# Moving two row sums and one adjacency product between the engines and stages of a fused graph and attention kernel

**Trace summary.** The page is one execution under the profiler, slowest core; times in us unless marked ns, Lnnn a source line. Parts: engine busy times, 40 slices in busy tenths (PEclk is TensorE's granted clock), DMA queues, the critical chain, the costliest instruction groups (busy, mean ns, idle before and its releaser), DMA issues.

```text
span 899.8 us, 15384 instructions
## 1 busy us (share of the span) xinstructions
PE 723.9 (80%) x5089; PEld 532.9 (59%) x5091; DVE 674.7 (75%) x2307; ACT 477.3 (53%) x707; POOL 236.8 (26%) x489
## 2 busy tenths in 40 slices
PE   4999999859999475999999886967779778775294
PEld 2455555418999442677777676744447577675153
DVE  6658677733444458898980879999899999996768
ACT  4777686214555244464653572849687577602141
POOL 3401330355666207100000241133151341500000
PEclk9999999788999678899999998978889898798588
DMA  8664000085877300000000000000000003001001
GB/s 160 99 100 76 25 19 7 26 205 152 231 226 218 118 0 1 1 1 1 2 1 1 1 2 1 2 1 1 0 1 2 1 2 94 1 2 30 0 4 44
DMA packets 47366, 41.93 MB, mean 47 GB/s; under 512 B 7376, under 2 KB 44112, under 8 KB 47280
## 3 DMA queue, kind: packets, MB, share of 16 engines
q1 hardware_dynamic: 29488, 19.95, 8.2%
q0 software_dynamic: 11456, 14.62, 7.9%
q10 hardware_dynamic: 6336, 6.32, 2.8%
HBM read 39.69 MB, written 9.57 MB: 55 GB/s over the span
## 4 chain that ended last, share of the span: by engine, by line
DVE 37%; PE 19%; issue 4%; ACT 3%; DVEq 1%; POOLq 0%; POOL 0%; ACTq 0%
DVE big L1519 6%; PE bank L1925 5%; PE bank L2021 4%; PE bank L2004 4%; DVE cand L1438 4%; DVE rm L1293 3%; DVE hacc L1433 2%; DVE big L1508 2%; DVE cand L1299 2%; DVE cand L1458 2%; DVE big L1505 2%; DVE top L1453 2%; ACT big L1768 1%; PE bank L1932 1%; PE bank L2185 1%
## 5 line engine op out<-in xcount | busy, mean ns | idle before, releaser
L2004 PE MATMUL bank<-ident,big 128*128 128x128 f32 x512 | 81.4, 311 | 34.7 <-DVEq L1551 25.6
L1768 ACT ACTIVATE big<-bank 128x512 f32<-128x512 f32 x128 | 70.4, 597 | 73.4 <-PE bank L2004 73.3
L2004 PEld LDWEIGHTS bank<-ident,big 128*128 128x128 f32 x512 | 63.0, 157 | 62.3 <-DVEq L1551 26.5
L1925 PE MATMUL bank<-kk,qq 64*128 64x512 f32 x256 | 79.9, 752 | 19.0 <-ACT big L1738 19.0
L1932 PE MATMUL bank<-parts,adjT 128*128 128x128 bf16 x1536 | 90.0, 221 | 3.4 <-DVE xnT L1388 3.4
L1932 PEld LDWEIGHTS bank<-parts,adjT 128*128 128x128 bf16 x1536 | 88.4, 99 | 6.0 <-DVE xnT L1388 3.8
L1738 ACT ACTIVATE big<-bank,negm 128x2048 f32<-128x2048 f32 x32 | 62.7, 1958 | 51.7 <-DVE fsc L1555 40.0
L1519 DVE SCALAR_TENSOR_TENSOR big<-big,st 128x2048 f32<-128x2048 f32 x32 | 75.2, 2388 | 5.0 <-PE bank L2004 5.0
L399 POOL DMA_INDIRECT ys_scratch<-big,parts x62 | 59.9, 966 | 33.3 <-ACT big L754 23.6
L844 PE MATMUL bank<-big,xn 128*128 128x512 f32 x128 | 62.2, 608 | 5.7 <-DVE big L546 5.7
L828 PE MATMUL bank<-xnT 128*128 128x512 f32 x128 | 62.8, 615 | 2.3 <-DVE xnT L535 2.3
(11 more groups left out here) (358 smaller groups left out, 1484.7 us busy)
## 6 DMA issues: line engine op xcount, KB each, us to landing
big<-in_L_ffn_w_dram SPq DMA_DIRECT2D x93, 128.0 KB
big<-in_adj_dram POOLq DMA_DIRECT2D x8, 512.0 KB, 7.7
big<-xs_scratch ACTq DMA_DIRECT2D x31, 132.0 KB
kk<-in_adj_dram POOLq DMA_DIRECT2D x4, 512.0 KB, 8.1
qq<-in_adj_dram POOLq DMA_DIRECT2D x4, 512.0 KB, 10.0
xs_scratch<-hacc SPq DMA_DIRECT2D x9, 132.0 KB
xs_scratch<-hacc ACTq DMA_DIRECT2D x8, 132.0 KB
res<-in_x_dram SPq DMA_DIRECT2D x4, 256.0 KB, 6.2
```

The lines of the kernel that those rows point to most:

```text
L1768: nc.scalar.activation(MT[:, 4 * q:4 * q + 4, s * P:(s + 1) * P], bank[:, 5 + q % 2, :].rearrange("p (j i) -> p j i", j=4), ACT.Copy).then ...
L1925: nc.tensor.matmul(bank[:, c, :], qq[lo:lo + DA, (g * G + s) * P:(g * G + s + 1) * P], kk[lo:lo + DA, c * CH:(c + 1) * CH], start=True, st ...
L2004: mm = nc.tensor.transpose(bank[:, 5 + q % 2, j * P:(j + 1) * P], mk[:, s, jt * P:(jt + 1) * P], ident[:, :])
```

**Old kernel.**

- measured, median of 3: 898.16 us (896.19 to 901.53)
- profiled execution, its own time: 901.53 us
- profiled execution, span: 899.8 us
- TensorE matmul busy (PE): 723.9 us, 80%
- VectorE busy (DVE): 674.7 us, 75%
- ScalarE busy (ACT): 477.3 us, 53%
- GpSimd busy (POOL): 236.8 us, 26%

**Task.**

```
x   : 2048 x 128 fp32, adj : 2048 x 2048 of 0 and 1, all in fp32
x = x + L0_gnn(layernorm(x), adj)      # softmax-like graph product
x = x + L0_ffn(layernorm(x))           # 16 experts, each row goes to its top 2; y = y_first + y_second
x = x + L1_gnn(layernorm(x), adj):
      R = (adj + I) / rowsum
      for n in range(2):
          A  = top_p_attention(Xa)     # 2048 x 2048 softmax, cut to its top 0.9, renormalised
          Xf = R @ Xf ; Xa = A @ Xa
          Z += Xf @ U1[n].T + Xa @ U2[n].T
      layernorm(X + Z) * g + b
x = x + L1_ffn(layernorm(x))           # 8 experts, one softmax for all rows
```

**Change tried.**

`take_rows` leaves the addition of the two expert results to TensorE for the chunks 2 and 3: two products with the identity add up in a PSUM bank, and VectorE adds that bank to `res`. They stand in TensorE's list behind the turned row sums. `rx_first(0)` moves from the start of the second pass into the first pass, right behind `flag_sum(0)`, and now writes bank 4; `take_w(0)` moves from the start of the second pass to the end of group 1 of the first. The waits move with them.

```diff
 def take_rows(c):
     ts = slice(c * TPC, (c + 1) * TPC)
-    dve.wait_ge(b_got[c], 32)
-    ch.link(nc.vector.tensor_tensor(yg[:, 0, ts, :], yg[:, 0, ts, :], yg[:, 1, ts, :], ALU.add))
-    ch.link(nc.vector.tensor_tensor(res[:, ts, :], res[:, ts, :], yg[:, 0, ts, :], ALU.add))
+    if c < 2:
+        dve.wait_ge(b_got[c], 32)
+        ch.link(nc.vector.tensor_tensor(yg[:, 0, ts, :], yg[:, 0, ts, :], yg[:, 1, ts, :], ALU.add))
+        ch.link(nc.vector.tensor_tensor(res[:, ts, :], res[:, ts, :], yg[:, 0, ts, :], ALU.add))
+    else:
+        dve.wait_ge(c_sum, c - 1)
+        ch.link(nc.vector.tensor_tensor(res[:, ts, :], res[:, ts, :],
+                                        bank[:, 4 + c, :].rearrange("p (t d) -> p t d", t=TPC), ALU.add))
     tile_stats(ch, res, range(ts.start, ts.stop))
...
     mm.then_inc(rsum_done, 1)
+    pe.wait_ge(y_out, 2 * MB)
+    for c in range(2, NC):
+        pe.wait_ge(b_got[c], 32)
+        for k in range(2):
+            mm = nc.tensor.matmul(bank[:, 4 + c, :], ident[:, :],
+                                  yg[:, k, c * TPC:(c + 1) * TPC, :].rearrange("p t d -> p (t d)"),
+                                  start=(k == 0), stop=(k == 1))
+        mm.then_inc(c_sum, 1)
...
-WU = [7, 4, 7, 4, 7, 4, 4, 4]
+WU = [4, 4, 7, 4, 7, 4, 4, 4]
... VectorE, end of group(n, g):
+    if n == 0 and g == 1:
+        take_w(0)
... VectorE, start of the second pass:
     dve.wait_ge(c_resb, NT)
-    take_w(0)
     count(0, 0)
... ScalarE, take_pv(g):
-    if g == 0:
-        act.wait_ge(ab_fin, NC)
... TensorE, turn_x(n, c):
     if n:
         pe.wait_ge(xa_out, (c + 1) * TPC)
+        pe.wait_ge(w_done, G)
... TensorE, rx_first(0):
         pe.wait_ge(ab_fin, NC)
-        pe.wait_ge(c_kk_a, 2 + 4)
... TensorE, first pass:
     flag_sum(0)
+    rx_first(0)
     for g in range(1, NG):
         turn_mk(0, g - 1, range(2))
... TensorE, second pass, u_quad:
-    if j == 0:
-        pe.wait_ge(w_done, G)
...
     for c in range(2, NC):
         make_qq(1, c)
-    rx_first(0)
     logits(1, 0, 1)
```

More of the change, by code:

```diff
@@ L276, in build @@
         negb = sb("negb", [P, P], BF16)
-        c_ld, c_ldg, c_wt, c_wt_out, c_id = (sem("c_" + v) for v in ("ld", "ldg", "wt", "wt_out", "id"))
+        c_ld, c_ldg, c_wt, c_wt_out, c_id, c_sum = (sem("c_" + v) for v in ("ld", "ldg", "wt", "wt_out", "id", "sum"))
         def load_y(eng, k):
```

**Forecast.** Pace was set by VectorE's row sums before attention, mostly TensorE in the first pass, both in turn at the second's start. +5.3 +3.3 -3.3, less about 1 us, gave +4.3 us: 902.5 us, range 898 to 907.

**After the run.** Slower: a run takes 0.81% more time than it did.

| | before | after |
|---|---|---|
| median of 8 runs | 897.65 us (896.19 to 901.67) | 904.98 us (903.60 to 908.13) |
| ratio, 95% interval | | 1.0081 (1.0062 to 1.0099) |
| profiled execution, its own time | 901.53 us | 903.87 us |
| profiled execution, span | 899.8 us | 902.1 us |
| PE / DVE / ACT / POOL busy | 723.9 / 674.7 / 477.3 / 236.8 us | 728.7 / 674.4 / 477.1 / 237.0 us |

What follows compares the result with a forecast made beforehand.

Steps and rivals of the forecast that it cites:

- the expert rows' two last chunk sums on TensorE: Ahead of the attention block: sums wait behind adj's row-sum products at clock 0.50; 5.3 us lost instead of 1.4 gained.
- The adjacency product in the first pass: Behind the first flag sum: unit 0's product waits for GpSimd, holds back transposes; logits end about 3.3 us later.
- Its absence from the second pass: Start of second pass: without unit 0's 96 matmuls, count starts when exp ends, near 498.7 instead of 502.07; 3.3 us gained.
- A warmer TensorE behind the sums: After the chunk sums: a TensorE at higher clock may give back about 1 us.
- the two clock terms: The 3.3 us gain at the second pass's start and the about 1 us a warmer TensorE may give back.
- the clock term: After the chunk sums: about 1 us that a warmer TensorE may give back.

**Why the prediction was right, and which terms of its sum were not.**

The forecast was 902.5 us in a range of 898 to 907, +4.3 us; measured were 904.98 us, +7.3. The side and the range held, by a thin margin in the chances: slower by over 0.5% had 0.47, within 0.5% had 0.43.

- **Main cause: the expert rows' two last chunk sums on TensorE.** They stood in its list behind 6.98 us of products that turn the row sums of adj, at a granted clock of 0.50, while VectorE, free to add, idled 5.93 us and then 0.80 us. The last row statistics began 5.48 us later, counted from the stage's first add; forecast were 5.3 us. With these sums alone put into the kernel before, it took 903.04 us against 898.21, ratio 1.0063 (1.0046 to 1.0080). With the row sums of adj turned ahead of that, in a stretch where TensorE was idle, the changed kernel took 900.29 us, ratio 1.0029, and 2.97 of the 5.48 us were gone. The other 2.51 us are the four fp32 products, 5.84 us from landing to the last and most of it at a granted clock of 0.50, which replace two VectorE adds of 0.7 us; how much of it is the low clock no run separates.
- **The adjacency product in the first pass: right.** Forecast was a loss of 3.3 us, as the product of the first of the eight units would run behind GpSimd's splits at the low clock and hold back transposes and logits. It took 7.96 us, and the row maxima behind it came 3.0 us later for good.
- **Its absence from the second pass: mis-sized.** Forecast was a gain of 3.3 us, as VectorE's count would start when exp ends; it did start 3.2 us earlier, but the row maximum behind it only 2.1. The step that failed is the one that took the next logits at their old 1.99 us. With the product gone TensorE stood idle for 2.79 us, its granted clock was 0.50 at 505 to 507 us, and they took 3.40 us. With 40 spare products in the gap they took 1.99 us again and 1.08 us came back. The Trainium skill, "TensorE: Matmul & The Clock Gate", Part 1, says that the throttled state is the default and that activity releases it; the traces agree here (clock 1.00 up to 503.5 us, 0.50 after the gap, 3.40 us for the same eight instructions; 1.00 throughout 500 to 506 us with the spare products in it).
- **A warmer TensorE behind the sums, forecast to give 1 us back: not in the changed kernel's trace, but in two others.** The clock reached 1.00 at 314 to 316 us, but TensorE then idled while VectorE finished the layer norm, and at 320 to 326 us it was 0.50 again. The shift grew from 5.48 to 6.00 us there. In the profiled executions with the sums alone and with the 40 spare products, whose lists are the same up to there, the clock came back earlier and the shift shrank from 5.93 to 4.96 and from 5.80 to 4.75 us. So the forecast 1 us comes in some executions and not in others; how often, so few traces can't say.
- **The sum.** +6.0, +3.0, -2.1 and -0.3 in the rest of the second pass make +6.6 us by the two traces, inside the measured 5.6 to 8.9 (0.62% to 0.99% of 897.65). The forecast of the change fell 3.0 us short: the two clock terms missed by 1.2 and 1.5 us, the others by 0.4 us to the other side, and the timed medians differ by 0.7 us more than the traces. As the clock term shows, a sum from two single executions can be off by 1 us or more.
- **The move alone is worth nothing.** With the product moved and all four sums left on VectorE, the kernel took 897.23 us against 898.21, ratio 0.9996 (0.9984 to 1.0008).

**What to carry to other kernels.**

Before work is handed to an engine that looks idle, read what stands ahead of it in that engine's list and at what clock the engine runs there: here 1.4 us of VectorE's adds became 6.18 us of products behind a 6.98 us queue. Taking work out of a gap also takes away what kept TensorE at its high clock; price the next instructions at the low one before booking the whole gap as a gain. And where TensorE and VectorE hand work back and forth, an idle stretch hides only a part of a product put into it: in the first pass TensorE had idled 4.18 us in front of the transposes, the product there took 7.96 us, and 3.0 us of delay stayed.

**What the runs showed of the hardware.**

- The same row-sum products (1-row operands, 32 instructions) took 6.98 us at a granted clock of 0.50 and 3.73 us, at 1.00, where they ran right behind other TensorE work. In the kernel before, TensorE was busy with them from 305.07 to 312.05 us, and the clock stayed at 0.50 throughout: work that counts as busy in the profile did not raise it.
- Beside each other, sometimes VectorE and sometimes GpSimd is drawn out. In the kernel before and in the changed one, two mask instructions of VectorE (normally 2.35 us) took 3.3 and 2.7 us beside GpSimd's casts and subtractions, of which one cast took 2.48 instead of 0.61 us and one subtraction 3.01 instead of 1.15, and 128x2 operations behind them about 1.0 instead of 0.16 us. In the profiled execution with the chunk sums alone, the first mask kept its 2.35 us, GpSimd's 1.15 us subtraction took 3.31, and the stage came out 1.8 us shorter. The Trainium skill, "SBUF — State Buffer", section "SBUF: two separate sides", calls the port pair that the two share an exclusive lock, held by one of them for a whole instruction. That one side keeps its time while the other is drawn out agrees with it; that the first to start gets it can't be read here, as VectorE's recorded start was 0.03 to 0.06 us ahead in all six traces, and in five of them VectorE was drawn out. No run took GpSimd's work away.
- Single traces carry such turns of luck. In the second pass the row maxima 25 and 27 fell 1.8 to 2.75 us earlier or later between profiled executions, while the timed medians did not follow (with the product moved alone the profiled execution took 901.07 us, the median 897.23); the place where a shift begins is surer than its value at the end.
